# Phase A of a four-phase vision tower: attention scores issued round the row groups, and a new order of work on all four engines

## The chip, the core and the metric

The kernel runs on one core of a Trainium2 chip. The metric is the time of the whole program on the device, in microseconds (us), as the median of several runs. The engines are TensorE (PE in the profile, its weight loads PEld), VectorE (DVE), ScalarE (ACT), GpSimd (POOL) and SyncE (SP), which issues the transfers.

## The reference

64 images of 196 tokens of 192 features pass through four blocks, each added to what came in: a linear-attention block with a gated feed-forward part (after the token embedding), a ternary feed-forward block, a softmax-attention block and a quantized feed-forward block. Only the embedding and the first block are touched here:

```
tokens = patches @ W.T + b                       # h
x      = layernorm(h)                            # x0
latent = silu(rmsnorm(x) @ w_comp)
q,k,v  = split(latent @ w_qkv)                   # 12 heads of 16
q,k    = elu(rope(rmsnorm(q or k))) + 1
gate   = clip(sigmoid(amp * cos(phase) * temperature) * 1.2 - 0.1, 0.05, 0.95)
out    = causal sum over tokens of (q.k) * decay * gate * v, over the same sum without v
x      = x + (rmsnorm(out) @ w_proj) * silu(latent @ w_outgate)
y      = x + (silu(rmsnorm(x) @ w1) * (rmsnorm(x) @ w2)) @ w3
h      = h + y
```

The causal sum has no softmax, so it is computed as masked scores within a chunk of 128 tokens plus a carried state from the chunks before.

## The kernel before, in words

All 12,544 tokens are treated as one row of 49 tiles of 256 tokens, and a tile as two chunks `c` of 128 tokens (lines 30 to 56). Phase A (`phase_a`, from line 225) is a software pipeline written out by hand in the body of each engine. In one iteration a body handles up to four tiles at once: `s0` is embedded and its layernorm statistics are taken; `s1` is projected to the latent, to q, k, v and gates, and its q and k get norm, rotation and features; `s2` goes through attention, the output projection and the residual `x1`; `s3` goes through the feed-forward part and becomes `h_new`, which SP stores. Every engine executes its own body in the order in which it is written, and the engines wait for each other on counting semaphores. `reuse(engine, done, n, bufs)` (line 59) waits until a buffer of an earlier tile is free.

TensorE's order in one iteration (lines 526 to 655) is: embed `s0` (line 539, bank 0), latent of `s1` (548, bank 1), `all_scores` of `s2` chunk 0 (497, banks 4 to 7), `project(0)` of `s1` (503, 504), `all_scores` chunk 1, the state products (564, bank 1), `project(1)`, `attend` chunk 0 (511 and 514), `gate_up` 0 of `s3` (485), `attend` chunk 1, `gate_up` 1, `by_token` (523), `gate_up` 2, transposes of `o` (479), `gate_up` 3, the output projection (617), transposes of `xn`, transposes of the q and k features (632), in the first 35 iterations one small matmul of a threshold search that is carried along for the next phase, the down projection (647), and transposes of `xf`.

The scores of one chunk are 12 products, one a head. Head `4g+j` lies in partitions `32j` to `32j+15` of `qk_t`, so `j` names a row group of the array, and its scores go to bank `4+j`. A float32 product is two instructions, so the page counts 24 for a chunk. The loop has `j` outside and `g` inside:

```
for j in range(4):
    if c: pe.wait_ge(st_masked, (n - 1) * 8 + j + 1)
    for g in range(HG): ... matmul(bank[4 + j][..g..], qk_t[row group j, key g], qk_t[row group j, query g])
    last.then_inc(st_done, 1)
```

VectorE multiplies each bank of scores by the causal mask (line 1044) and so frees it for the other chunk. `attend` sums the masked scores with v (511, rotating over four column groups of the array) and then adds the carried state (514); chunk 0 goes to bank 1 and chunk 1 to bank 0 (`sums_p`, line 330). ScalarE copies these sums out (688), TensorE turns them round, VectorE divides (1122 to 1126) and makes `o_ready`.

VectorE's order (lines 1005 to 1177): the search's counts, `h`, the latent's silu, layernorm statistics, the eight score masks, the state, the mask and bounds of `s1`, the norm of q and k by an iteration of short steps (1078 to 1098) with the two `xn` and two output gates between them, `qk_n`, feed-forward tile 0 (965, 968), the sine parts (1112), division to `o`, feed-forward tile 1, rotation sum (1137), tile 2, features (1145), tile 3, `attn` and `x1` (1157, 1162), the search's decision and `h_new` (1177). GpSimd does the small per-token scalings, the cosine parts (827), the gate polynomial, `v_f`, `x0` (788) and the residual sums `h_x0` (791) and `h_x1` (852).

Of the kernel before, what the change touches and what calls it, by code (L numbers as in the profile page):

```python
# [224 lines left out]
def phase_a(nc, t, dst, bank, sem, stored, quant):  # L225
    with ExitStack() as ctx:
# [103 lines left out]
        sums_p = [bank[1][:, 0:HG * FC], bank[0][:, 0:HG * FC]]  # L330
# [64 lines left out]
        steps_v = Steps(s("steps_on_vector"))  # L395
        prep_d = s("decay_on_vector")
# [77 lines left out]
        def _(pe):  # L474
# [32 lines left out]
            def attend(n, p, c):  # L507

                for g in range(HG):
                    for j in range(4):  # L510
                        pe.matmul(sums_p[c][32 * j:32 * j + 32, g * FC:(g + 1) * FC], v_f[:, p, c, 4 * g + j, :],
                                  scores[:, c, j * HG + g, :], start=(g == 0), stop=False, skip_group_check=True)
                for g in range(HG):
# [12 lines left out]
            def body(s0, s1, s2, s3, early):  # L526
                if s0:
# [13 lines left out]
                    last.then_inc(tok_done, 1)  # L541
                if s3:
# [14 lines left out]
                if s2:  # L557
                    all_scores(*s2, 1)
# [61 lines left out]
                if s0:  # L620
                    n, p = s0
                    pe.wait_ge(xn_ready, n * 2)
                    transpose4(xt_p, xn).then_inc(xt_done, 1)
                if s1:
# [11 lines left out]
                if s3 and early:  # L636

                    pe.wait_ge(quant.counted, s3[0])
                    if s2:
                        pe.wait_ge(attn_ready, s2[0])  # L640
                    pe.matmul(sum_p, quant.ones[:], quant.counts[:], start=True, stop=True).then_inc(quant.summed, 1)
                if s3:
                    n, p = s3
                    pe.wait_ge(gated_ready, n * GJ)
                    for c in range(C):
                        for j in range(GJ):
                            last = pe.matmul(down_p[:, c, :], gated[:, j, c * FC:(c + 1) * FC], w_down[:, j, :],
                                             start=(j == 0), stop=(j == GJ - 1))
                    last.then_inc(down_done, 1)
# [16 lines left out]
        def _(act):  # L666
# [23 lines left out]
            def body(s0, s1, s2, s3):  # L690
# [14 lines left out]
                if s2:  # L705
                    copy_sums(s2[0], 0)
                if s3:
                    tanh_up(s3[0], 0)
                if s2:
                    copy_sums(s2[0], 1)  # L710
                if s3:
                    tanh_up(s3[0], 1)
                if s2:
# [5 lines left out]
                if s2:  # L719
                    act.wait_ge(ot_done, s2[0])  # L720
                    nc.scalar.copy(o_t[:], xt_p).then_inc(ot_copied, 1)
                if s3:
                    tanh_up(s3[0], 2)
# [6 lines left out]
                if s3:  # L730
                    tanh_up(s3[0], 3)
# [11 lines left out]
                if s2:  # L743
                    n, p = s2
                    act.wait_ge(x1_ready, n)
                    for c in range(C):
                        last = nc.scalar.activation(junk[:, 2 + c], x1[:, c, :], ACT.Square, accum_out=x_ms[:, c:c + 1])
                    last.then_inc(x1_squared, 1)
                if s0:
                    n, p = s0  # L750
                    act.wait_ge(xt_done, n)
                    nc.scalar.copy(xn_t[:], xt_p).then_inc(xt_copied, 1)
                if s2:
                    n, p = s2
# [3 lines left out]
                    last.then_inc(xf_ready, 1)  # L758
                if s1:
# [7 lines left out]

                    act.wait_ge(amp_ready, n)
                    nc.scalar.activation(gate[:, 8, :], gate[:, 7, :], ACT.Tanh, scale=half_temp[:, 0:1])\
                        .then_inc(base_tanhed, 1)  # L770
                if s2:
                    act.wait_ge(xft_done, s2[0])
                    nc.scalar.copy(xf_t[:], xt_p).then_inc(xft_copied, 1)  # L773
# [4 lines left out]
        def _(pool):  # L778
            ts, tt = nc.gpsimd.tensor_scalar, nc.gpsimd.tensor_tensor

            def body(s0, s1, s2, s3):
                link = lambda ins: steps_p.link(pool, ins)
                steps_p.begin(pool)
                if s1:
# [6 lines left out]
                    tt(h_x0[:, p], h[:, p], x0[:, p], ALU.add).then_inc(hx0_ready, 1)  # L791
                if s0:
# [10 lines left out]
                    tt(r_both[:, p], rr, r, ALU.mult).then_inc(ln_scaled, 1)  # L803
                f = reso[:].rearrange("p c h f -> p (c h) f")
# [27 lines left out]
                if s1:  # L832
                    cos_part(*s1, 0)
                    cos_part(*s1, 1)
                if s2:
# [5 lines left out]
                if s1:  # L841
                    for q in (2, 1, 0):
                        link(tt(G[6], G[6], G[2], ALU.mult))
                        link(tt(G[6], G[6], G[3 + q], ALU.add))
                if s2:
                    n, p = s2
                    pool.wait_ge(x1_squared, n)
# [3 lines left out]
                    reuse(pool, hn_ready, n)  # L851
                    tt(h_x1[:, p], h_x0[:, p], attn[:], ALU.add).then_inc(hx_ready, 1)
                if s1:
# [3 lines left out]
                    tt(G[7], G[6], G[0], ALU.mult).then_inc(amp_ready, 1)  # L857

# [29 lines left out]
        def _(dve):  # L888
# [73 lines left out]
            def gated_ffn(n, j):  # L962
# [3 lines left out]
                    .then_inc(silu_ready, 1)  # L966
                dve.wait_ge(silu_ready, (n - 1) * GJ + j + 1)
                tt(gated[:, j, :], up_silu[:, j, :], gu_p[j % 2][:, N2:2 * N2], ALU.mult)\  # L968
                    .then_inc(gated_ready, 1)

# [34 lines left out]
            def body(s0, s1, s2, s3, early):  # L1005
                link = lambda ins: steps_v.link(dve, ins)
                steps_v.begin(dve)
                if s3 and not s2:
                    tally(1)
                if s3 and early:  # L1010
# [6 lines left out]
                    last.then_inc(quant.counted, 1)  # L1017
                if s0:
# [3 lines left out]
                    tt(h[:, p], tok_p, b_tok[:].unsqueeze(1).broadcast_to([FC, C, D]), ALU.add).then_inc(h_ready, 1)  # L1022
                if s1:
# [3 lines left out]
                    stt(lat[:], lat_tanh[:], 1.0, lat_p, ALU.add, ALU.mult).then_inc(lat_ready, 1)  # L1027
                if s0:
# [8 lines left out]
                if s2:  # L1037
                    n, p = s2
                    dve.wait_ge(mask_ready, n * 2)
                    for c in range(C):  # L1040

                        for j in range(4):
                            dve.wait_ge(st_done, (n - 1) * 8 + c * 4 + j + 1)
                            tt(scores[:, c, j * HG:(j + 1) * HG, :],  # L1044
                               bank[4 + j][:, 0:HG * FC].rearrange("p (g n) -> p g n", g=HG),
                               mask[:, p, c, :].unsqueeze(1).broadcast_to([FC, HG, FC]), ALU.mult).then_inc(st_masked, 1)
# [9 lines left out]
                    link(stt(held[1], held[0], marks[:, p, 2, 0:1], added[0], ALU.mult, ALU.add))  # L1056
# [3 lines left out]
                if s1:  # L1060


                    n, p = s1
                    dve.wait_ge(rows_loaded[p], landed(n, p, 4))
                    for c in range(C):
                        stt(mask[:, p, c, :], at_query[:, p, c, :], rows_in[:, p, c, ROW - 1:ROW], causal[:],
                            ALU.is_ge, ALU.mult).then_inc(mask_ready, 1)
                    reuse(dve, inner_ready, n * 2, 4)
                    position_of, last_of = rows_in[:, p, :, ROW - 1], at_query[:, p, :, FC - 1]
                    tt(marks[:, p, 0, :], position_of, lane[:], ALU.is_gt)  # L1070
                    tt(marks[:, p, 1, :], position_of, last_of, ALU.is_le)
                    ts(marks[:, p, 2, :], last_of, float(FC - 1), None, ALU.is_gt).then_inc(marked, 1)
                    square_sums(n, 0)
                    steps_v.mark(square_sums(n, 1))
# [4 lines left out]
                    steps_v.mark(ts(qk_i[:], ms.bitcast(I32), 1, None, ALU.logical_shift_right))  # L1079
                if s0:  # L1080
                    norm_x(*s0, 0)
# [1240 lines left out]
```

## Time and profile before

| | |
|---|---|
| median of 3 runs | 3288.17 us (3283.8 to 3289.67) |
| the profiled execution | 3279.58 us, of which the span 3277.8 us |
| busy in the span | PE 92%, PEld 80%, DVE 71%, ACT 43%, POOL 51% |
| first and last start of `h_new` (one each iteration of phase A) | 134.9 and 1674.2 us |

Busy shares are of the whole span; phase A is its first half. The digits of the page's second part are tenths of 40 equal slices of the span. Matmul durations in the trace contain the time that the array needs to deliver, so neighbours overlap: the rate of a block is its length by its count, not the duration of one.

### The profile page before, as it was taken

To read this page: it belongs to the slowest core of one execution; us is meant where nothing else is said; L and a number is where in the kernel's file an instruction comes from. 1 tells how busy PE (TensorE), PEld (TensorE's weight loads), DVE (VectorE), ACT (ScalarE), POOL (GpSimd) and SP (SyncE) were. 2 spreads that over 40 slices of the span, in tenths; PEclk is the share of its full clock that TensorE was granted. 3 is DMA by queue.
4 is the path that set the end of the run, shared out by engine and by line. 5 is a ranking of instruction groups with operands and counts; after the bars stand their busy time and mean duration, and the time that the engine had idled before them with its cause. 6 is when DMAs were issued, how large, how long until landed. Compare 5 with 4: busy or idle time off the path is not lost. (4 is left out here: it accounts for less than half of the span.)

```text
span 3277.8 us, 82705 instructions
## 1 busy us (share of the span) xinstructions
PE 3012.7 (92%) x28414; PEld 2631.1 (80%) x28414; DVE 2316.0 (71%) x6843; ACT 1423.2 (43%) x3547; POOL 1672.5 (51%) x3513
## 2 busy tenths in 40 slices
PE   3899999999999999999969999977999999999996
PEld 3788888888888888787758888866888888888885
DVE  3778787888788776767646666657767776767765
ACT  1333343434343434343323433422655565656654
POOL 3555555555555555555436666643444444444444
PEclk8999999999999999999879999988999999999997
DMA  3111111111111111111011211221111111111110
GB/s 93 31 43 32 41 32 41 32 41 35 39 38 36 44 31 44 30 44 31 12 41 58 65 58 58 65 68 28 29 30 29 29 29 29 29 29 29 29 29 20
DMA packets 254846, 126.75 MB, mean 39 GB/s; under 512 B 139604, under 2 KB 253012, under 8 KB 254676
## 3 DMA queue, kind: packets, MB, share of 16 engines
q1 hardware_dynamic: 254772, 125.80, 15.1%
q8 instruction: 42, 0.69, 0.1%
q14 instruction: 32, 0.26, 0.0%
HBM read 90.26 MB, written 29.04 MB: 36 GB/s over the span
## 5 line engine op out<-in xcount | busy, mean ns | idle before, releaser
L485 PE MATMUL bank<-a_xf_t,a_w_gu 96*128 96x256 f32 x1568 | 379.0, 385 | 7.1 <-ACT a_xf_t L773 0.7
L485 PEld LDWEIGHTS bank<-a_xf_t,a_w_gu 96*128 96x128 f32 x1568 | 284.6, 191 | 51.3 <-DVE a_gated L968 18.5
L1405 ACT ACTIVATE b_gelu<-bank,b_b,b_scale 128x256 f32<-128x256 f32 x294 | 139.2, 569 | 291.6 <-PE bank L1345 291.6
L539 PE MATMUL bank<-a_w_tok,a_pixels 128*128 128x192 f32 x1176 | 205.8, 333 | 34.5 <-DVE keep L954 33.1
L1370 PE MATMUL bank<-b_w_centred,b_gelu 128*128 128x193 f32 x1176 | 207.9, 333 | 27.2 <-DVE b_h_new L1568 14.7
L2223 DVE TENSOR_TENSOR c_v<-bank,c_b_v 64x192 f32<-64x192 f32 x196 | 69.7, 356 | 226.0 <-PE bank L1950 224.1
L539 PEld LDWEIGHTS bank<-a_w_tok,a_pixels 128*128 128x128 f32 x1176 | 194.6, 194 | 39.6 <-DVE keep L954 33.1
L1370 PEld LDWEIGHTS bank<-b_w_centred,b_gelu 128*128 128x128 f32 x1176 | 194.3, 192 | 37.8 <-ACT b_gelu L1405 19.6
L1044 DVE TENSOR_TENSOR a_scores<-bank,a_mask 128x384 f32<-128x384 f32 x392 | 190.9, 548 | 42.8 <-PE bank L497 42.5
L497 PEld LDWEIGHTS bank<-a_qk_t 16*128 16x128 f32 x2352 | 172.7, 188 | 44.4 <-DVE a_scores L1044 25.6
L699 ACT ACTIVATE a_qk_sq<-bank 128x384 f32<-128x384 f32 x98 | 48.1, 491 | 344.4 <-PE bank L504 344.4
L497 PE MATMUL bank<-a_qk_t 16*128 16x128 f32 x2352 | 191.5, 291 | 1.5 <-ACT a_xf_t L773 1.5
L1819 PE MATMUL bank<-c_y_t,c_w_q 96*128 96x128 f32 x1176 | 165.3, 296 | 0.5 <-ACT c_y_t L1991 0.5
L2093 POOL TENSOR_TENSOR c_h_new<-c_o,c_f_hb 128x384 f32<-128x384 f32 x49 | 48.6, 992 | 225.9 <-DVE c_o L2216 225.9
L1819 PEld LDWEIGHTS bank<-c_y_t,c_w_q 96*128 96x128 f32 x1176 | 156.1, 211 | 1.2 <-ACT c_y_t L1991 0.9
L1819 PE MATMUL bank<-c_y_t,c_w_k 96*128 96x128 f32 x1176 | 154.7, 284 | 0.0
L1950 PEld LDWEIGHTS bank<-c_v,c_p_t 128*64 128x64 f32 x2352 | 126.4, 140 | 34.0 <-ACT c_p_t L1998 24.1
L1819 PEld LDWEIGHTS bank<-c_y_t,c_w_k 96*128 96x128 f32 x1176 | 152.4, 201 | 0.0
L1950 PE MATMUL bank<-c_v,c_p_t 128*64 128x34 f32 x2352 | 137.5, 228 | 15.1 <-ACT c_p_t L1998 14.8
L2013 ACT ACTIVATE c_g<-bank,c_cols 128x256 f32<-128x256 f32 x294 | 143.8, 562 | 7.9 <-PE bank L1827 2.2
L827 POOL TENSOR_TENSOR a_qk_c<-a_qk_n,a_rows_in 128x192 f32<-128x192 f32 x196 | 115.6, 620 | 60.3 <-DVE a_qk_n L1100 60.3
L1978 ACT ACTIVATE c_q_t<-bank,c_b_qk 128x128 f32<-128x128 f32 x294 | 86.4, 364 | 133.9 <-PE bank L1819 133.9
(322 smaller groups left out, 8138.4 us busy)
## 6 DMA issues: line engine op xcount, KB each, us to landing
residual<-a_h_new SPq DMA_DIRECT2D x49, 192.0 KB, 2.1
b_h_in<-residual SPq DMA_DIRECT2D x49, 192.0 KB, 2.5
b_h_res<-residual SPq DMA_DIRECT2D x49, 192.0 KB, 2.5
residual<-b_h_new SPq DMA_DIRECT2D x49, 192.0 KB, 1.9
c_h_in<-residual SPq DMA_DIRECT2D x196, 48.0 KB, 2.1
c_h_res<-residual SPq DMA_DIRECT2D x196, 48.0 KB, 2.1
out<-c_h_new SPq DMA_DIRECT2D x196, 48.0 KB, 1.9
a_pixels<-pixels SPq DMA_DIRECT2D x14, 588.0 KB, 4.5
```

What stands on the lines that cost most here:

```text
L485: last = pe.matmul(gu_p[j % 2][:, part * N2:(part + 1) * N2], w_gu[:, k, part, j * 128:(j + 1) * 128], xf_t[:, k, :], start=(k == 0), stop ...
L497: last = pe.matmul(bank[4 + j][:, g * FC:(g + 1) * FC], qk_t[r, p, c, 1, g, :], qk_t[r, p, c, 0, g, :], start=True, stop=True)
L539: last = pe.matmul(tok_p[:, c, :], pixels[:, p, k, c * FC:(c + 1) * FC], w_tok[:, k, :], start=(k == 0), stop=(k == PIX_T - 1))
L827: last = tt(qk_c[:, c, hs, :], qk_n[:, c, hs, :], rows_in[:, p, c, part * DH:(part + 1) * DH].unsqueeze(1) .broadcast_to([FC, H, DH]), ALU ...
L1044: tt(scores[:, c, j * HG:(j + 1) * HG, :], bank[4 + j][:, 0:HG * FC].rearrange("p (g n) -> p g n", g=HG), mask[:, p, c, :].unsqueeze(1).br ...
L1370: last = pe.matmul(down_p[:, c, :], gelu[:, p, j, c * 128:(c + 1) * 128], w2_c[:, j, :], start=(j == 0), stop=(j == HJ - 1))
L1405: nc.scalar.activation(gelu[:, p, j, :], up_p[j], ACT.Gelu_apprx_tanh, bias=b1[:, j:j + 1], scale=scale[:, 0:1]).then_inc(gelu_ready, 1)
L1819: last = pe.matmul(to[:, g_ * 128:(g_ + 1) * 128], w[:, k, g_, :], y_t[:, p, k, :], start=(k == 0), stop=(k == KT - 1))
L1950: last = pe.matmul(o_p[64 * b:64 * b + 64, pair * 34:(pair + 1) * 34], p_t[:, pair, 64 * b:64 * b + 64], v[:, p, b, pair].rearrange("p a b ...
L1978: last = nc.scalar.activation(q_t[:, p, g_, :], q_p[:, g_ * 128:(g_ + 1) * 128], ACT.Identity, bias=b_qk[:, 0, g_:g_ + 1], scale=DH ** -0.5)
L2013: nc.scalar.activation(g[:, p, j, :], up_p[j // 2][:, j % 2 * N2:(j % 2 + 1) * N2], ACT.Gelu, bias=cols[:, 1, j:j + 1], scale=cols[:, 0, j ...
L2223: last = tt(v[rws, p, :, :, o_, 0:DH].rearrange("p b r e -> p (b r) e"), v_p[rws, :].rearrange("p (r e) -> p r e", e=DH), b_v[rws].rearran ...
```

## The change

Nothing of what is computed changes. In the diff:

- `sums_p` swaps its banks: chunk 0's attention sums go to bank 0, the embedding's bank, chunk 1's to bank 1.
- `all_scores` has `g` outside and `j` inside, so successive products go to different row groups; `st_done` of all four comes in the last round.
- TensorE: scores of chunk 0 move ahead of the latent, scores of chunk 1 ahead of `project(0)`. Both score parts of `attend` come after `gate_up` 0, then both state parts (`attend_state`). The down projection (with the search's matmul) moves ahead of the q and k transposes.
- VectorE: mask building of `s1` comes first in the iteration; the masks of scores 0 ahead of the silu, bounds and statistics, those of scores 1 behind them; the second state step is put behind `xn` 0 and the square sums; the tile's `silu` and `gated` steps are split and dealt out; `xn` 1 behind `qk_n`; the second sine part behind `gated` 1; the features behind `x1`.
- ScalarE: both copies of sums behind the tanh of feed-forward tile 0; tanh 2 ahead of the squares of `o`; tanh 3 ahead of the exponentials; the copy of `xn_t` and the squares of `x1` ahead of the inner-feature copies; the `xf` copies ahead of the `qk_t` copies.
- GpSimd: `h_x0` behind the layernorm scales; the gate polynomial ahead of the scales of `o`; `h_x1` ahead of the scales of `x1`, now with a wait for `attn_ready`.

```diff
-        sums_p = [bank[1][:, 0:HG * FC], bank[0][:, 0:HG * FC]]
+        sums_p = [bank[0][:, 0:HG * FC], bank[1][:, 0:HG * FC]]
...
             def all_scores(n, p, c):
 
-                for j in range(4):
-                    if c:
-                        pe.wait_ge(st_masked, (n - 1) * 8 + j + 1)
-                    for g in range(HG):
+                for g in range(HG):
+                    for j in range(4):
+                        if c and g == 0:
+                            pe.wait_ge(st_masked, (n - 1) * 8 + j + 1)
...
-                    last.then_inc(st_done, 1)
+                        if g == HG - 1:
+                            last.then_inc(st_done, 1)
...
                     last.then_inc(tok_done, 1)
+                if s2:
+                    pe.wait_ge(qkt_copied, s2[0] * 4)
+                    reuse(pe, hn_ready, s2[0], 2)
+                    all_scores(*s2, 0)
...
                     last.then_inc(lat_done, 1)
                 if s2:
-                    pe.wait_ge(qkt_copied, s2[0] * 4)
-                    reuse(pe, hn_ready, s2[0], 2)
-                    all_scores(*s2, 0)
+                    all_scores(*s2, 1)
...
                     project(1)
-                if s2:
-
-                    n, p = s2
-                    pe.wait_ge(kv_masked, n)
-                    reuse(pe, state_ready, n, 1)
-                    attend(n, p, 0)
...
-                    pe.wait_ge(st_masked, n * 8)
-                    pe.wait_ge(state_ready, n)
                     if s0:
                         pe.wait_ge(h_ready, s0[0])
+                    pe.wait_ge(st_masked, n * 8)
+                    pe.wait_ge(kv_masked, n)
+                    attend(n, p, 0)
                     attend(n, p, 1)
+                    reuse(pe, state_ready, n, 1)
+                    attend_state(n, p, 0)
+                    pe.wait_ge(state_ready, n)
+                    attend_state(n, p, 1)
...
+                if s2:
+
+                    n, p = s2
+                    pool.wait_ge(attn_ready, n)
+                    reuse(pool, hn_ready, n)
+                    tt(h_x1[:, p], h_x0[:, p], attn[:], ALU.add).then_inc(hx_ready, 1)
+                    pool.wait_ge(x1_squared, n)
+                    link(tt(x_r[:], x_ms[:], eps[:FC, 2, 0:C], ALU.add))
+                    tt(x_r[:], x_r[:], power[:FC, 0:C], ALU.pow).then_inc(xr_ready, 1)
```

## Rows read from the trace of the kernel before

**Rows 1.** The page: busy time by engine, and the clock in 40 slices

```profile
PE 3012.7 (92%) x28414; PEld 2631.1 (80%) x28414; DVE 2316.0 (71%) x6843; ACT 1423.2 (43%) x3547; POOL 1672.5 (51%) x3513
...
PEclk8999999999999999999879999988999999999997
```

**Rows 2.** Line 1177, the last step of each iteration of phase A

```profile
L1177 DVE TENSOR_TENSOR a_h_new<-bank,a_h_x x49: 557/557/559, 134.9 to 1674.2; 128x384 f32<-128x384 f32 x49
```

**Rows 3.** Stretches: length, then busy us of PE, PEld, DVE, ACT, POOL, clock, DMA

```profile
133.00:1180.00 1047.00, 1013.73 (x7865) 856.67 (x7865) 830.79 (x2427) 410.75 (x1257) 588.39 (x1486) 0.99 0.16 38
...
166.90:199.10 32.20, 31.14 (x247) 26.50 (x246) 25.96 (x77) 12.81 (x40) 18.28 (x47) 1.00 0.16 39
297.90:331.30 33.40, 33.00 (x247) 27.15 (x246) 26.19 (x76) 12.79 (x40) 18.34 (x47) 0.95 0.14 36
```

**Rows 4.** TensorE's order of time in one iteration: start us, length us, group

```profile
1206.54 4.14 PE L539 MATMUL bank<-a_w_tok,a_pixels 128*128 128x192 f32 x24 [0.21 <-issue]
1210.52 1.03 PE L548 MATMUL bank<-a_xn_t,a_w_comp 96*128 96x256 f32 x4
1211.48 1.92 PE L497 MATMUL bank<-a_qk_t 16*128 16x128 f32 x24
1213.33 0.99 PE L503 MATMUL bank<-a_w_lat,a_lat 128*128 128x432 f32 x2
...
1214.90 1.92 PE L497 MATMUL bank<-a_qk_t 16*128 16x128 f32 x24
1216.75 1.55 PE L564 MATMUL bank<-a_v_f,a_qk_f 128*128 128x68 f32 x12
...
1218.92 0.81 PE L504 MATMUL bank<-a_w_lat,a_lat 128*128 128x384 f32 x2
1219.66 0.86 PE L511 MATMUL bank<-a_scores,a_v_f 128*32 128x128 f32 x24
1220.45 0.94 PE L514 MATMUL bank<-a_qk_t,a_state 128*128 128x128 f32 x6
1221.22 1.89 PE L485 MATMUL bank<-a_xf_t,a_w_gu 96*128 96x256 f32 x8
1223.04 0.86 PE L511 MATMUL bank<-a_scores,a_v_f 128*32 128x128 f32 x24
...
1226.99 1.90 PE L485 MATMUL bank<-a_xf_t,a_w_gu 96*128 96x256 f32 x8
1229.82 0.64 PE L479 MATMUL bank<-a_ident,a_o 128*96 128x128 f32 x4 [0.92 <-DVE a_o L1126]
1230.60 1.99 PE L485 MATMUL bank<-a_xf_t,a_w_gu 96*128 96x256 f32 x8
...
1235.48 2.77 PE L647 MATMUL bank<-a_w_down,a_gated 128*128 128x192 f32 x16
1238.12 0.64 PE L479 MATMUL bank<-a_ident,a_xf 128*96 128x128 f32 x4
```

**Rows 5.** VectorE's order of time in the same iteration

```profile
1213.21 1.95 DVE L1044 TENSOR_TENSOR a_scores<-bank,a_mask 128x384 f32<-128x384 f32 x4
1215.86 1.95 DVE L1044 TENSOR_TENSOR a_scores<-bank,a_mask 128x384 f32<-128x384 f32 x4 [0.70 <-PE bank L497]
...
1220.52 1.00 DVE L958 TENSOR_REDUCE a_qk_ms<-a_qk_sq 128x24 f32<-128x384 f32 x2
...
1229.14 0.62 DVE L1126 TENSOR_TENSOR a_o<-bank,a_den 128x192 f32<-128x192 f32 x2
...
1234.72 0.56 DVE L1162 TENSOR_TENSOR a_x<-a_x,a_attn 128x384 f32<-128x384 f32 x1
```

**Rows 6.** Durations (min/median/max ns): VectorE's sine parts, then GpSimd's `h_x1`

```profile
L1112 DVE TENSOR_TENSOR a_qk_s<-a_qk_n,a_rows_in x184: 344/608/755, 155.2 to 1620.5; 128x192 f32<-128x192 f32 x184
...
L852 POOL TENSOR_TENSOR a_h_x<-a_h_x,a_attn x47: 993/997/1002, 133.5 to 1629.5; 128x384 f32<-128x384 f32 x47
```

**Rows 7.** Line 497, durations (min/median/max ns) from 1180 to 1640 us

```profile
L497 PE MATMUL bank<-a_qk_t x709: 270/270/577, 1179.8 to 1637.3; 16*128 16x128 f32 x178
```

More of the change, by code:

```diff
@@ L623, in body @@
                     transpose4(xt_p, xn).then_inc(xt_done, 1)
+                if s3:
+                    n, p = s3
+                    pe.wait_ge(gated_ready, n * GJ)
+                    for c in range(C):
+                        for j in range(GJ):
+                            last = pe.matmul(down_p[:, c, :], gated[:, j, c * FC:(c + 1) * FC], w_down[:, j, :],
+                                             start=(j == 0), stop=(j == GJ - 1))
+                    last.then_inc(down_done, 1)
+                if s3 and early:
+                    pe.wait_ge(quant.counted, s3[0])
+                    if s2:
+                        pe.wait_ge(attn_ready, s2[0])
+                    pe.matmul(sum_p, quant.ones[:], quant.counts[:], start=True, stop=True).then_inc(quant.summed, 1)
                 if s1:
@@ L635, in body @@
                             last.then_inc(qkt_done, 1)
[L636 to L649, printed above, removed]
                 if s2:
@@ L729, in body @@
                         nc.scalar.activation(qk_e[:, c], qk_x[:, c], ACT.Exp, bias=minus_one[:, 0:1]).then_inc(exp_ready, 1)
-                if s3:
-                    tanh_up(s3[0], 3)
+                if s0:
+                    n, p = s0
+                    act.wait_ge(xt_done, n)
+                    nc.scalar.copy(xn_t[:], xt_p).then_inc(xt_copied, 1)
+                if s2:
+                    n, p = s2
+                    act.wait_ge(x1_ready, n)
+                    for c in range(C):
+                        last = nc.scalar.activation(junk[:, 2 + c], x1[:, c, :], ACT.Square, accum_out=x_ms[:, c:c + 1])
+                    last.then_inc(x1_squared, 1)
                 if s1:
@@ L834, in body @@
                     cos_part(*s1, 1)
+                if s1:
+                    for q in (2, 1, 0):
+                        link(tt(G[6], G[6], G[2], ALU.mult))
+                        link(tt(G[6], G[6], G[3 + q], ALU.add))
                 if s2:
@@ L841, in body @@
                 if s1:
[L842 to L847, printed above, removed]
-                    link(tt(x_r[:], x_ms[:], eps[:FC, 2, 0:C], ALU.add))
-                    tt(x_r[:], x_r[:], power[:FC, 0:C], ALU.pow).then_inc(xr_ready, 1)
-                    reuse(pool, hn_ready, n)
-                    tt(h_x1[:, p], h_x0[:, p], attn[:], ALU.add).then_inc(hx_ready, 1)
-                if s1:
                     n, p = s1
@@ L969, in gated_ffn, with mask_scores, gate_out, sin_part @@
                     .then_inc(gated_ready, 1)
+            def mask_scores(n, p, c):
+                for j in range(4):
+                    dve.wait_ge(st_done, (n - 1) * 8 + c * 4 + j + 1)
+                    tt(scores[:, c, j * HG:(j + 1) * HG, :],
+                       bank[4 + j][:, 0:HG * FC].rearrange("p (g n) -> p g n", g=HG),
+                       mask[:, p, c, :].unsqueeze(1).broadcast_to([FC, HG, FC]), ALU.mult).then_inc(st_masked, 1)
+            def gate_out(n, p, c):
+                dve.wait_ge(act_read, (n - 1) * 2 + c + 1)
+                stt(out_gate[:, p, c, :], gate_tanh[:, c, :], 1.0, vg_p[c][:, D:2 * D], ALU.add, ALU.mult)\
+                    .then_inc(gate_ready, 1)
+            def sin_part(n, p, c):
+                dve.wait_ge(qkn_ready, (n - 1) * 2 + c + 1)
+                qn = qk_n[:, c].rearrange("p (t h) e -> p t h e", t=2)
+                qs = qk_s[:, c].rearrange("p (t h) e -> p t h e", t=2)
+                for a, b in ((0, 8), (8, 0)):
+                    sin = rows_in[:, p, c, 2 * DH:4 * DH].rearrange("p (t e) -> p t e", t=2)[:, :, a:a + 8]
+                    last = tt(qs[:, :, :, a:a + 8], qn[:, :, :, b:b + 8],
+                              sin.unsqueeze(2).broadcast_to([FC, 2, H, 8]), ALU.mult)
+                last.then_inc(qks_ready, 1)
             N = N_W // 128
@@ L1017, in body @@
                     last.then_inc(quant.counted, 1)
+                if s1:
+                    n, p = s1
+                    dve.wait_ge(rows_loaded[p], landed(n, p, 4))
+                    for c in range(C):
+                        stt(mask[:, p, c, :], at_query[:, p, c, :], rows_in[:, p, c, ROW - 1:ROW], causal[:],
+                            ALU.is_ge, ALU.mult).then_inc(mask_ready, 1)
                 if s0:
@@ L1038, in body @@
                     n, p = s2
[L1039 to L1046, printed above, removed]
+                    mask_scores(n, p, 1)
                     dve.wait_ge(kv_done, n)
@@ L1063, in body @@
                     n, p = s1
[L1064 to L1074, printed above, removed]
                     r, half = qk_r[:, 0, :], qk_r[:, 1, :]
@@ L1122, in body @@
                         last = tt(den[:, 0, of[c]], sums[c][:, :, DH], rows_in[:, p, c, 4 * DH + H:4 * DH + 2 * H], ALU.max)
-                    link(last)
-                    link(nc.vector.reciprocal(den[:, 1, :], den[:, 0, :]))
+                    den_v.link(dve, last)
+                    den_v.mark(nc.vector.reciprocal(den[:, 1, :], den[:, 0, :]))
+                if s3:
+                    silu(s3[0], 1)
+                if s2:
+                    den_v.wait(dve)
                     for c in range(C):
@@ L1131, in body @@
                 if s1:
+                    sin_part(*s1, 1)
+                if s3:
+                    silu(s3[0], 2)
+                    gated_ffn(s3[0], 2)
+                if s1:
                     n, p = s1
@@ L1138, in body @@
                 if s3:
[L1139 to L1146 removed]
+                    silu(s3[0], 3)
                     gated_ffn(s3[0], 3)
```

129 lines of the change are left out of this document (71 added, 58 removed).

## The prediction, written before the changed kernel ran

> **What bounds the kernel now.** I read the page first. TensorE is busy 92% of the span and VectorE 71%, and TensorE's clock is at its upper level, 2.4 GHz, nearly throughout phase A [rows 1]. Phase A makes 49 tiles, the last step of each starting from 134.9 to 1674.2 us [rows 2], 48 intervals of 32.07 us on average. The view by stretches then shows that within phase A TensorE is busy for 1013.7 of 1047 us, 97%, VectorE for 79% and GpSimd for 56% [rows 3]. So an iteration's length is TensorE's own list of work plus the few waits in it, and an edit is worth what it takes from that list, less what new waits it opens. The order of time shows the list [rows 4]: blocks follow each other without a hole, but for 0.92 us until `o` is there (1228.9 to 1229.82) and about 0.3 us ahead of the block at 1230.60, which waits for the second feed-forward tile. The changed order must be judged by VectorE's place in it too, since VectorE makes most of what TensorE waits for.
>
> I place the changed order beside this one, with zero at the end of the embedding, 1206.54 + 4.14 = 1210.68. Times marked + are from there. The old iteration then has its second scores at +4.2, the end of `project(1)` at 1218.92 + 0.81, +9.05, `o` ready at 1229.14 + 0.62, +19.1, and the `xf` transposes at +27.4 [rows 4, 5].
>
> **Scores round the row groups: -2.1 us an iteration.** A chunk's 24 instructions take 1.92 us, 0.08 each, in an order that stays six instructions in a row group [rows 4]. The nearest row with the other order is line 511: also 24 instructions of 128 moving elements, rotating over four column groups, in 0.86 us. A full-array block of the same width (line 514) takes 0.94 us for 6, some 0.12 each after the first. So 1.92 us is between "one after the other" (24 x 0.12 = 2.9) and "four at once" (0.86): the old order already overlaps at the seams between groups. I take 0.86, the row that it is nearest to in kind, and keep 1.4 (two at once) and 2.9 as ends. Each chunk saves 1.06, both 2.1.
>
> **The second scores move up against the masks: +1.0.** VectorE can start masking chunk 0 when all four groups end, at about +0.8, behind `h`. Four masks take 1.95 us and go at 0.47 each [rows 5], so they end at +1.35, +1.8, +2.3 and +2.75. TensorE has done the latent (1.0 us) at +1.8 and starts scores 1, but the fourth group waits for the fourth mask, to +2.8. The block's last matmul then starts at +3.35 instead of +2.4. What is queued behind it is `project(0)`, whose latent silu stands behind the four masks on VectorE and is ready at +3.1, so no further wait. Then `project(0)` +3.55, the state products +5.0, `project(1)` +6.4 to +8.0. That is 1.05 earlier than +9.05: -2.1 and +1.0, as it must be.
>
> **Attention sums together: -0.3.** From the first matmul of `attend` 0 to `gate_up` 0 behind it, 1219.66 to 1221.22, are 1.56 us [rows 4]. The last matmul of a block only delivers for some 0.27 us [rows 7], so the two blocks' own pace is 0.86 + 0.94 less twice 0.27, 1.26; the other 0.3 are holes where the array changes between full and column-tiled work. With both score parts together one entry and one exit less are paid. `gate_up` 0 goes +7.8 to +9.7, the sums +9.7 to +12.7. `gate_up` 1 begins at +12.5, against +13.9 before (1224.6 less 1210.68). In the old place of chunk 0's sums they had to wait for bank 1 only; bank 0 asks for `h`, done at +0.7.
>
> **`o` comes in time: -1.3.** VectorE's run from the second square sum to `o` takes from about 1221.0 to 1229.76, 8.8 us, nearly without idling [rows 5]. In the new order the second square sum can start when `project(1)` ends and ScalarE has squared, +8.0 + 0.5, so +8.55; before, the score masks, state and `s1` mask stood ahead of it. The run loses one `xn` (0.3) and one sine part (0.9) and gains a state step (0.35) and a silu (0.35): 8.3 us, `o` at +16.9. TensorE is done with `gate_up` 2 at about +16.8, so the 0.92 us falls to 0.1 or so, with the refill behind it 1.0 gained; tile 1 is ready at +17.2, when it is wanted, another 0.3. What is late next is the tail.
>
> **The tail: +0.4.** `gate_up` 3 from +17.2, output projection +18.8 to +20.3, `xn` +20.3, and the down projection (2.77 us) +20.6 to +23.4. It needs tile 3, whose silu follows the tanh at +19.5: ready at +20.4, just in time. VectorE then does `attn` (+20.4 to +21.1), `x1` (0.56) and the two feature steps (about 1.05). The new wait for `attn_ready` on GpSimd lets `h_x1` start as soon as `attn` is there, so its 1.0 us lies on top of `x1` and the features; before, it ran when VectorE was idle. What such an overlap costs is seen at the sine parts: 344 ns at least, 755 at most [rows 6]. `x1` has twice the elements, so 0 to 0.8 us; I take 0.4. The Trainium skill (GPSIMD Engine Reference, section 1, Specifications) says that GpSimd's SBUF interfaces are shared with VectorE and contended by VectorE instructions with two SBUF inputs, which `x1` is; the spread in rows 6 agrees, and by that rule the upper end, 0.8, would be nearer. So features at +22.6 and +23.1, squares of `x1` on ScalarE to +23.0, the inner copies to +23.7 and +24.4, `xf` to +25.05. TensorE has the q and k transposes of chunk 0 at +23.7, 0.45 late, chunk 1 at +24.4, `xf` at +25.1. This is +0.4 against a tail without waits. What stands behind these transposes is the next embedding.
>
> **Edits at nothing.** `s1`'s mask building at the head of VectorE's body (0.6 us) lies in its idle time beside the embedding (from about +25 to the next zero), where in the first 35 iterations the search's counts lie too, and still fit. Bounds and statistics stay ahead of masks 1, which have until +6.0. `v_f`, `x0`, and the four `qk_t` copies, now last on ScalarE, end around +28, ahead of the scores. SP's queue: the rows for `s1` are fetched at `o_ready`, now 2 us earlier, and wanted some 12 us later. The search's matmul moves with the down projection; its decision on VectorE still ends some 4 us ahead of the next embedding's end. If one of these covers were gone, it would cost its excess over 1 to 2 us of slack.
>
> **The sum.** -2.1 + 1.0 - 0.3 - 1.3 + 0.4 = -2.3 us an iteration, some 30.0 instead of 32.3 in iterations at full clock. Of 48 intervals the last two are draining and count half: 47 x 2.3 = 108 us. One term goes the other way. A few iterations are longer: rows 3 show one of 33.40 at a mean clock of 0.95, that is with a short stretch at 1.2 GHz, against 32.20. Ahead of such a stretch TensorE does the second scores and the state products, narrow work. In the new order scores 0, the latent and scores 1 with its mask waits lie together from 0 to +3.6. I expect about twice as many such stretches, some 10 more at 1.2 us: +12. Net -96 us: 3279.6 less 96 is 3183.6 for an execution like the profiled one. The median shown is 8.6 above that execution, so I forecast 3192 us.
>
> **Rivals.** (1) Only two row groups run at once, 1.4 us a chunk: the 128-column loads would be the limit, which line 511 with 32 columns doesn't show. +0.5 at scores 0, and 0.4 more behind the masks: 0.9 x 47 = 42, 3235 us. For it: only seams are seen overlapping now; against: nothing there is slower for it. (2) VectorE's tail is the bound: `x1` and the sine parts pay the upper end beside GpSimd, 0.7 us more an iteration, 33 us, 3225 us. Rows 6 speak for it; that in rows 4 TensorE has no hole in its old tail speaks only of the old order. (3) The clock falls once in every iteration behind the new narrow stretch: 1.2 us in 36 further iterations, 43 us, 3235 us. (4) The other side: changing the row group with every instruction serializes them at 0.12, 2.9 us a chunk. Then scores 0 end at +2.9, the masks at +4.9, scores 1 at +7.7, `project(1)` at +12.1, and the chain to `o` and the tail carry 2 us an iteration over the old: +94 us, 3382 us. It decides from about 2.0 us a chunk. Against it: 1.92 us is already under 24 x 0.12, so different groups do overlap. The Trainium skill (TensorEngine Tiling (Array Packing), Key Properties) has it that a change of tiling mode drains the engine but a change of tile alone does not; by it this rival falls, and no row of before rotates row groups here. (5) The change moves waits about and gives nothing, because every saving is returned at VectorE's chain: 3288 us; VectorE's 79% leaves room, so little speaks for it.
>
> **How the numbers follow.** The forecast has 0.52, rivals 1 to 3 have 0.14, 0.11 and 0.09, rival 4 has 0.06, rival 5 0.03, and 0.05 is for a gain over 135 us, where the mask wait and the tail cost nothing. A difference under 0.2%, 6.6 us, can't be told from none here. The first three rivals are all faster than 3282: 0.87 for faster with the last; 0.04 for the same; 0.09 for slower, since the tail, the clock and two groups together can add up too. The range: no mask wait and no tail gives -3.7 x 47 = -174 at the best, of which I take -135, 3153; upwards rivals 1 and 3 with some of 2 give 3256.
>
> **What would show it.** Right: line 497's blocks at about 0.86 us for chunk 0 and 1.6 for chunk 1, with its wait on the masks; line 479's wait for `o` gone; the interval of line 1177's successor near 30. Wrong: blocks of 1.4 us (rival 1), holes of TensorE ahead of the q, k and `xf` transposes over 1 us (rival 2), a clock under 0.97 in the steady stretch (rival 3), blocks over 2 us (rival 4).

## The result, and the profile after

The changed kernel takes 3217.05 us as the median of 4 runs (3208.58 to 3219.63), against 3288.36 us for the kernel before. The ratio is 0.9781, with a 95% interval from 0.9765 to 0.9798: 71 us faster. The forecast was 96 us faster, 3192 us, with a range from 3153 to 3256. The profiled execution took 3208.58 us, of which 3206.8 us are the span, against 3279.58 and 3277.8 before.

The page of the changed kernel, and the last step of each iteration, to be laid beside [rows 1] and [rows 2]:

```profile
PE 2935.8 (92%) x28414; PEld 2571.6 (80%) x28414; DVE 2367.3 (74%) x6843; ACT 1441.0 (45%) x3547; POOL 1698.8 (53%) x3513
...
L1224 DVE TENSOR_TENSOR a_h_new<-bank,a_h_x x49: 545/558/559, 136.3 to 1600.6; 128x384 f32<-128x384 f32 x49
```

The counts are the same, so no work went. TensorE's busy time fell by 77 us, while VectorE's rose by 51 us without one more instruction: some of its steps became longer. Phase A ends 73.6 us earlier (1600.6 against 1674.2 us), which is the whole gain and 2.6 us more.

Two consecutive iterations and the steady stretch, by the view of stretches (length, busy us of PE, PEld, DVE, ACT and POOL, TensorE's clock, DMA), of the changed kernel:

```profile
1030.29:1061.36 31.07, 30.05 (x247) 25.46 (x246) 27.08 (x76) 13.19 (x40) 18.65 (x46) 1.00 0.16 39
1061.36:1091.85 30.49, 29.60 (x246) 25.25 (x244) 27.10 (x77) 13.01 (x40) 18.69 (x46) 1.00 0.16 40
...
170.00:1400.00 1230.00, 1190.57 (x9723) 1009.09 (x9722) 1045.82 (x2949) 521.73 (x1556) 744.58 (x1836) 1.00 0.16 39
```

At full clock two iterations take 61.56 us now, 30.8 each; before, the intervals mostly alternated between 32.12 and 32.48, 32.3 on average. That is 1.5 us each, where the prediction had 2.3. The mean of the first 45 intervals fell by more, from 32.46 to 30.80: before, 8 of the 45 held a stretch at the lower clock, and these cost 0.23 us when spread over all 45; now one does, and it costs 0.04.

TensorE's order of time in an iteration of the changed kernel, the answer to [rows 4] (the embedding ends at 1128.11 + 0.33 = 1128.44, the zero of the prediction's walk):

```profile
1128.11 0.33 PE L545 MATMUL bank<-a_w_tok,a_pixels 128*128 128x192 f32 x1
1128.36 0.95 PE L499 MATMUL bank<-a_qk_t 16*128 16x128 f32 x24
1129.24 1.13 PE L558 MATMUL bank<-a_xn_t,a_w_comp 96*128 96x256 f32 x4
1130.31 1.96 PE L499 MATMUL bank<-a_qk_t 16*128 16x128 f32 x24
...
1135.74 0.81 PE L507 MATMUL bank<-a_w_lat,a_lat 128*128 128x384 f32 x2
...
1138.20 1.52 PE L514 MATMUL bank<-a_scores,a_v_f 128*32 128x128 f32 x48
1139.65 1.60 PE L520 MATMUL bank<-a_qk_t,a_state 128*128 128x128 f32 x12
...
1145.83 0.64 PE L481 MATMUL bank<-a_ident,a_o 128*96 128x128 f32 x4 [0.45 <-DVE a_o L1169]
...
1149.77 2.77 PE L635 MATMUL bank<-a_w_down,a_gated 128*128 128x192 f32 x16
1153.09 1.56 PE L652 MATMUL bank<-a_ident,a_qk_f 128*128 128x128 f32 x12 [0.56 <-ACT a_qk_f L753]
1154.49 0.62 PE L481 MATMUL bank<-a_ident,a_xf 128*96 128x128 f32 x4
```

Read it beside the walk. Scores 0 take 0.95 us, 1.92 before. Scores 1 take 1.96 us, though the same 24 instructions: they begin at +1.87, and VectorE's four masks of chunk 0, which free their banks, end only at 1131.28, +2.84:

```profile
1129.33 1.95 DVE L987 TENSOR_TENSOR a_scores<-bank,a_mask 128x384 f32<-128x384 f32 x4 [0.30 <-PE bank L499]
```

`project(1)` ends at +8.1 (forecast +8.0). The wait for `o` is 0.45 us and not 0.1, and a new one of 0.56 us stands ahead of the q and k transposes. `xf` begins at +26.05, forecast +25.1, before +27.4.

VectorE's and GpSimd's order of time at two places of the same iteration tell why VectorE is busier, first at the state step, then behind `x1`:

```profile
1135.78 1.00 DVE L1104 SCALAR_TENSOR_TENSOR a_state<-a_state,a_marks,a_kv 128x204 f32<-128x204 f32 x1
...
1150.31 0.56 DVE L1203 TENSOR_TENSOR a_x<-a_x,a_attn 128x384 f32<-128x384 f32 x1
1150.79 1.82 DVE L1209 SCALAR_TENSOR_TENSOR a_qk_f<-a_qk_e,a_qk_x 128x384 f32<-128x384 f32 x2
...
1135.55 1.00 POOL L809 TENSOR_TENSOR a_h_x<-a_h,a_x 128x384 f32<-128x384 f32 x1
...
1150.36 1.37 POOL L861 TENSOR_TENSOR a_h_x<-a_h_x,a_attn 128x384 f32<-128x384 f32 x1 [1.53 <-DVE a_attn L1198]
```

The state step took 0.43 us before and takes 1.00 us beside `h_x0`. The two feature steps took 1.06 us and take 1.82 beside `h_x1`, which itself grows from 1.00 to 1.37 us [rows 6]. So it is in all iterations but one for the state step, which once had its 0.43 us; durations (min/median/max ns) of the first state step, of `x1` and of `h_x1`, from 170 to 1520 us:

```profile
L1104 DVE SCALAR_TENSOR_TENSOR a_state<-a_state,a_marks,a_kv x44: 432/996/1000, 180.1 to 1505.3; 128x204 f32<-128x204 f32 x44
L1203 DVE TENSOR_TENSOR a_x<-a_x,a_attn x44: 557/558/559, 194.7 to 1519.8; 128x384 f32<-128x384 f32 x44
L861 POOL TENSOR_TENSOR a_h_x<-a_h_x,a_attn x44: 1287/1330/1375, 194.8 to 1519.9; 128x384 f32<-128x384 f32 x44
```

`x1` begins 0.05 us ahead of `h_x1` and keeps its time, and GpSimd's addition is the longer one; the state and feature steps begin while GpSimd is at work and are the longer ones. Steps of one kind show both in the kernel before: a sine part that began just ahead of a cosine part took 0.35 us while the cosine part took 0.73 (0.59 at most where no sine part overlapped it), and the next sine part, begun inside a cosine part, took 0.70:

```profile
1226.77 0.35 DVE L1112 TENSOR_TENSOR a_qk_s<-a_qk_n,a_rows_in 128x192 f32<-128x192 f32 x1
1226.78 0.73 POOL L827 TENSOR_TENSOR a_qk_c<-a_qk_n,a_rows_in 128x192 f32<-128x192 f32 x1
1227.04 0.70 DVE L1112 TENSOR_TENSOR a_qk_s<-a_qk_n,a_rows_in 128x192 f32<-128x192 f32 x1
```

### The profile page after: what moved, and what is told of

Same layout as the page of the kernel before. It is cut to its first block and busy times, and to the rows that moved or that the text cites. A ratio compares the mean times of both kernels' runs of the same rounds, so it can differ in the third digit from the quotient of the medians.

```text
span 3206.8 us, 82769 instructions
## 1 busy us (share of the span) xinstructions
PE 2935.8 (92%) x28414; PEld 2571.6 (80%) x28414; DVE 2367.3 (74%) x6843; ACT 1441.0 (45%) x3547; POOL 1698.8 (53%) x3513
## 5 line engine op out<-in xcount | busy, mean ns | idle before, releaser
L689 ACT ACTIVATE a_up_tanh<-bank 128x256 f32<-128x256 f32 x196 | 75.5, 385 | 260.6 <-PE bank L487 260.6
L1997 PE MATMUL bank<-c_v,c_p_t 128*64 128x34 f32 x2352 | 138.2, 228 | 17.3 <-ACT c_p_t L2045 17.1
L499 PE MATMUL bank<-a_qk_t 16*128 16x128 f32 x2352 | 145.3, 297 | 5.2 <-ACT a_qk_t L776 4.4
L499 PEld LDWEIGHTS bank<-a_qk_t 16*128 16x128 f32 x2352 | 109.7, 188 | 49.0 <-issue 26.2
```

Of the source, the lines that this page charges most:

```text
L499: last = pe.matmul(bank[4 + j][:, g * FC:(g + 1) * FC], qk_t[r, p, c, 1, g, :], qk_t[r, p, c, 0, g, :], start=True, stop=True)
L689: nc.scalar.activation(up_tanh[:, j, :], gu_p[j % 2][:, 0:N2], ACT.Tanh, scale=0.5)\
L1997: last = pe.matmul(o_p[64 * b:64 * b + 64, pair * 34:(pair + 1) * 34], p_t[:, pair, 64 * b:64 * b + 64], v[:, p, b, pair].rearrange("p a b ...
```

## The experiments

**The rotation by itself, and all but the rotation.** The first is the kernel before with the new loops of `all_scores`; the second is the changed kernel with the old ones:

```diff
-                for j in range(4):
-                    if c: ... wait for bank 4 + j
-                    for g in range(HG):
+                for g in range(HG):
+                    for j in range(4):
+                        if c and g == 0: ... wait for bank 4 + j
```

> The kernel before with only the loops of the scores turned (g outside, j inside). Theory A (the place of the masks decides): each block falls from 1.92 to about 0.9 us of matmul time, but all four groups' scores now come at the end of a block, so VectorE's masks of chunk 1 end as late as before; only the state products come some 0.3 us earlier and the interval of phase A falls by 0.3 to 0.5 us, 14 to 24 us in all (ratio 0.993 to 0.996). Theory B (TensorE's list alone decides): 2.1 us of matmul time less the mask wait, over 1 us an interval, 50 us or more (ratio under 0.986).

> The changed kernel with the old loops of the scores (j outside). Theory A: chunk 0's block is 1.06 us longer and moves everything behind it, while chunk 1's block loses its wait for masks and so costs little more; the interval rises by about 1.0 us, 47 us in all: 3264 us (ratio to before 0.993). Theory B: both blocks' 1.06 us are on the path, 2.1 us an interval, 3316 us, slower than before.

Measured: the rotation alone 3254.5 us, ratio 0.9913 (0.9897 to 0.9930); the changed kernel without it 3275.2 us, ratio 0.9976 (0.9965 to 0.9987). The medians hold two things. At full clock the interval with the rotation alone is 31.53 and 31.99 us in turn, 0.5 less than before; without the rotation 31.06 and 31.68, 0.6 more than in the changed kernel. So the rotation is worth 0.5 to 0.6 us an interval in either order, though two blocks of 0.95 us instead of 1.92 are 1.9 us less of instructions, and the new order is worth the other 0.9. Theory A has the mechanism; its 0.3 to 0.5 us for the first kernel fits the interval, though the ratio came out below its range of 0.993 to 0.996, and its 1.0 for the second was too much. Theory B is out for both. The other thing is the clock:

```profile
170.00:1400.00 1230.00, 1195.48 (x9380) 977.36 (x9378) 967.37 (x2843) 487.23 (x1492) 703.65 (x1770) 0.98 0.16 38
```

```profile
170.00:1400.00 1230.00, 1205.51 (x9340) 1035.76 (x9339) 996.48 (x2840) 501.79 (x1508) 721.88 (x1770) 0.98 0.16 38
```

These are the same stretch of the steady part, first with the rotation alone, then without it. Both are at a mean clock of 0.98, where the changed kernel is at 1.00 and the kernel before at 0.99. With the rotation alone 15 of 45 intervals have a fall, which cost 10 us in all, as much as the 8 falls before. Without the rotation 17 falls cost 31 us, against 2 us for the one of the changed kernel; so the 0.6 us an interval at full clock (26 us in 45) is only about half of the 58 us by which it is behind.

**GpSimd's two additions back.** `hx1_late` puts `h_x1` behind the scales of `x1`; `both_moved` also puts `h_x0` back ahead of the layernorm scales:

```diff
-                    pool.wait_ge(attn_ready, n)
-                    reuse(pool, hn_ready, n)
-                    tt(h_x1[:, p], h_x0[:, p], attn[:], ALU.add).then_inc(hx_ready, 1)
                     pool.wait_ge(x1_squared, n)
                     link(tt(x_r[:], x_ms[:], eps[:FC, 2, 0:C], ALU.add))
                     tt(x_r[:], x_r[:], power[:FC, 0:C], ALU.pow).then_inc(xr_ready, 1)
+                    reuse(pool, hn_ready, n)
+                    tt(h_x1[:, p], h_x0[:, p], attn[:], ALU.add).then_inc(hx_ready, 1)
```

> The changed kernel with GpSimd's h_x1 back behind the scales of x1. In the changed kernel the first feature step took 1.36 us on VectorE beside h_x1, 0.55 alone. Theory A (the two contend and this step is on the path to the q and k transposes): the step is back at 0.55 us, TensorE's 0.5 us hole ahead of the transposes is gone, the interval falls by 0.5 us, 24 us in all: 3193 us. Theory B (the tail is bound by ScalarE's squares and copies anyway): under 0.1 us an interval, 3213 to 3217 us.

> As hx1_late, and GpSimd's h_x0 back ahead of the layernorm scales. In the changed kernel the first state step took 1.00 us on VectorE beside h_x0, 0.43 before. Theory A (this delays the second square sum and with it o, for which TensorE waits 0.45 us): o comes 0.35 us earlier, the interval falls by 0.35 us beyond hx1_late, 16 us: 3177 us. Theory B (the square sums wait for ScalarE's squares, which end 0.3 us after the state step's old end): 0 to 0.1 us beyond hx1_late.

Measured: 3241.4 us, ratio 0.9883 (0.9855 to 0.9910), and 3220.9 us, ratio 0.9811 (0.9795 to 0.9828). Neither is faster than the changed kernel, and the first is 24 us slower: the times of both theories (3193 or 3213 to 3217 us for the first, 3177 us by theory A for the second) were missed. Yet at full clock both do what theory A said. The intervals are 29.83 and 30.43 us in `hx1_late`, 0.65 less than in the changed kernel, and the feature steps are short again (busy us and mean ns of one, from the groups by line of `hx1_late`):

```profile
L1208 DVE SCALAR_TENSOR_TENSOR a_qk_f<-a_qk_e,a_qk_x 128x384 f32<-128x384 f32 x86 | 43.8, 551 | 0.0
```

In `both_moved` intervals of 29.48 and 30.1 us occur, another 0.35 less; the first state step is back at 0.43 us, and TensorE's wait for `o` is gone but for 4 waits of 0.2 us at most in 1350 us. What took it back stands in the clock column: 21 of 45 intervals have a fall in `hx1_late` and 26 in `both_moved`, which cost 56 and 61 us. Stretches of `both_moved`: behind the embedding, the one after it, the rest of that iteration, then an interval with a short fall and one with none:

```profile
574.90:577.96 3.06, 3.06 (x41) 2.21 (x44) 2.76 (x7) 0.38 (x1) 1.36 (x2) 1.00 0.55 136
577.96:588.20 10.24, 10.24 (x41) 7.09 (x38) 4.78 (x17) 1.70 (x7) 2.39 (x7) 0.50 0.00 0
588.20:600.00 11.80, 11.56 (x107) 9.90 (x106) 10.91 (x37) 4.25 (x15) 8.23 (x26) 1.00 0.07 19
639.50:671.20 31.70, 31.51 (x248) 26.30 (x252) 26.50 (x76) 12.86 (x39) 18.43 (x48) 0.95 0.17 41
671.20:700.70 29.50, 29.39 (x248) 25.16 (x245) 26.27 (x76) 12.87 (x39) 17.40 (x46) 1.00 0.15 38
...
170.00:1400.00 1230.00, 1223.33 (x9657) 1026.58 (x9656) 1005.69 (x2922) 505.82 (x1535) 707.07 (x1818) 0.96 0.16 39
```

For 10.24 us from 577.96 on TensorE runs at 0.50, that is 1.2 GHz, and gets only 41 matmuls done, as many as in the 3.06 us ahead. Such an interval is 35 us long, one with a short fall 31.7 and one with none 29.5. The fall comes right behind scores 0, the latent and scores 1:

```profile
574.76 0.95 PE L499 MATMUL bank<-a_qk_t 16*128 16x128 f32 x24
575.64 1.13 PE L558 MATMUL bank<-a_xn_t,a_w_comp 96*128 96x256 f32 x4
576.70 1.68 PE L499 MATMUL bank<-a_qk_t 16*128 16x128 f32 x14
```

Nearly all falls of the steady part of `hx1_late` and `both_moved` begin 3 to 4.2 us behind the end of an embedding. Before the change they began some 7 us behind it, behind the second scores and the state products; with the rotation alone 6.3 to 7.0 us, without the rotation 3.0 to 5.2 us. So the place of the falls moves with that of the narrow work.

**Filling the wait.** `both_moved` with the latent made twice, the first time into unused columns:

```diff
                     pe.wait_ge(xt_copied, n)
+                    if s2:
+                        for k in range(KT):
+                            pe.matmul(bank[1][:LAT, N2:2 * N2], w_comp[:, k, :], xn_t[:, k, :],
+                                      start=(k == 0), stop=(k == KT - 1))
                     for k in range(KT):
```

> both_moved, where TensorE makes the latent twice, the first time into unused columns of the same bank: 0.86 us of full-array work in the place in which TensorE otherwise waits for the masks ahead of scores 1. At full clock the interval should stay within 0.2 us of both_moved's 29.8. Theory A (idling in the stretch behind the embedding is what lets the clock fall): falls are rare, 3160 to 3175 us. Theory B (the narrow scores make it fall, waits or not): as many falls as both_moved, 3220 us or a little more.

Measured: 3153.8 us, ratio 0.9607 (0.9591 to 0.9623). It does more work than `both_moved` and is 67 us faster. Its stretches and its order of time at the same place:

```profile
584.00:587.10 3.10, 3.10 (x47) 2.49 (x47) 2.50 (x5) 0.38 (x1) 0.80 (x1) 1.00 0.27 67
587.10:597.00 9.90, 9.90 (x109) 7.82 (x105) 9.26 (x35) 3.20 (x11) 5.20 (x18) 1.00 0.00 0
...
170.00:1400.00 1230.00, 1223.69 (x10258) 1050.83 (x10256) 1050.75 (x3044) 530.37 (x1610) 745.92 (x1904) 1.00 0.17 40
```

```profile
583.79 0.95 PE L499 MATMUL bank<-a_qk_t 16*128 16x128 f32 x24
584.67 1.13 PE L559 MATMUL bank<-a_xn_t,a_w_comp 96*128 96x256 f32 x4
585.64 1.03 PE L562 MATMUL bank<-a_xn_t,a_w_comp 96*128 96x256 f32 x4
586.60 1.10 PE L499 MATMUL bank<-a_qk_t 16*128 16x128 f32 x24
```

Scores 1 now take 1.10 us instead of being spread by the wait, and behind the place where `both_moved` fell to 0.50 the clock stays 1.00. The intervals are 29.47 and 30.06 us throughout, those of `both_moved` at full clock: that the falls come by the length of the interval alone is out, and so is theory B. The time is 6 us under theory A's range. Theory A holds in that the scores, as narrow as before, stand there without a fall once the wait is filled. The filling is full-array work too, so whether the wait's idling or the lack of such work beside the scores let the clock fall, this run can't tell. The PE column couldn't have shown this: it says busy throughout in both kernels, since the tails of matmuls cover the holes between them.

**The wait gone.** `split_embed` is the changed kernel with scores 0 between the two chunks of the embedding; `split_both` has GpSimd's two moves as well:

```diff
-                    for c in range(C): ... embed chunk c
-                    last.then_inc(tok_done, 1)
+                    embed(p, 0)
                 if s2:
                     pe.wait_ge(qkt_copied, s2[0] * 4)
                     reuse(pe, hn_ready, s2[0], 2)
                     all_scores(*s2, 0)
+                if s0:
+                    embed(s0[1], 1).then_inc(tok_done, 1)
...
+                if s2: ... mask_scores(*s2, 0)
                 if s0: ... tt(h[:, p], tok_p, b_tok ...)
-                if s2: ... mask_scores(*s2, 0)
```

> The changed kernel with scores 0 put between the two chunks of the embedding, and VectorE's four masks of chunk 0 ahead of h; so these masks are made while TensorE embeds chunk 1. Theory A (scores 1 waits some 1 us for the masks, on the path; and the clock falls behind the narrow stretch of scores, latent and mask waits): the wait is gone, the interval at full clock falls from 30.8 to 29.9 us, and the clock falls rarely since the scores of chunk 0 stand between two halves of full-array work: some 3172 us. Theory B (the wait is paid elsewhere, at o or in the tail, and whether the clock falls is a matter of the interval alone): the interval at full clock stays over 30.4 us, the clock falls in half of the iterations: 3217 us or more.

> As split_embed, with h_x1 and h_x0 on GpSimd moved as in both_moved. Theory A: 29.8 us at full clock less 0.9, 28.9 us, with few falls of the clock; 3115 to 3135 us. Theory B on the clock (it falls by the interval, as in both_moved): 28.9 + 1.3 us, 3170 to 3185 us.

Measured: 3180.6 us, ratio 0.9696 (0.9675 to 0.9717), and 3120.0 us, ratio 0.9505 (0.9490 to 0.9521). The last beats both kernels: 164 us faster than before (3283.8 us in this comparison), and by its ratio of 0.9505 beside the changed kernel's 0.9781 another 2.8% under that. Its order of time around the embedding and two intervals:

```profile
1149.90 2.19 PE L507 MATMUL bank<-a_w_tok,a_pixels 128*128 128x192 f32 x12
1152.02 0.95 PE L499 MATMUL bank<-a_qk_t 16*128 16x128 f32 x24
1152.90 2.22 PE L507 MATMUL bank<-a_w_tok,a_pixels 128*128 128x192 f32 x12
1154.96 1.03 PE L563 MATMUL bank<-a_xn_t,a_w_comp 96*128 96x256 f32 x4
1155.92 0.95 PE L499 MATMUL bank<-a_qk_t 16*128 16x128 f32 x24
```

```profile
1128.00:1157.00 29.00, 28.75 (x243) 24.32 (x243) 22.47 (x69) 12.86 (x39) 17.91 (x46) 1.00 0.18 42
```

Both score blocks take 0.95 us. The intervals are 28.88 and 29.17 us, as theory A had them, and the clock stays 1.00. In `split_embed` they are 30.1 and 30.41: 0.5 less than in the changed kernel, not 0.9. There VectorE's two long steps beside GpSimd are still in the path, and part of what scores 1 gained is waited for later: the wait for `o` is 0.66 us, where it was 0.45, and the 0.56 us ahead of the q and k transposes stay. Theory B is out; theory A was 0.4 us too high for that kernel, and its 3172 us 9 us too low.

**The attention sums apart.** The changed kernel with each state part directly behind its score part:

```diff
                     attend(n, p, 0)
-                    attend(n, p, 1)
                     reuse(pe, state_ready, n, 1)
                     attend_state(n, p, 0)
+                    attend(n, p, 1)
                     pe.wait_ge(state_ready, n)
                     attend_state(n, p, 1)
```

> The changed kernel with the attention sums in the order scores part 0, state part 0, scores part 1, state part 1, in the same place. Theory A (the prediction's term): two more changes between full and column-tiled work, 0.25 to 0.3 us an interval, 12 to 14 us: 3230 us. Theory B (TensorE waits 0.45 us for o behind this, and that wait swallows it): no change at full clock.

Measured: 3216.5 us, ratio 0.9793 (0.9777 to 0.9809), and intervals of 30.47 and 31.07 us, those of the changed kernel. TensorE's block of sums takes 3.23 us instead of 2.89, and the wait for `o` is gone. Theory B: the joined sums save nothing while TensorE waits for `o` behind them. This kernel, too, has one fall of the clock in 45 intervals.

## Why the prediction came out as it did

- **Scores round the row groups.** A block of 24 is 0.95 us, forecast 0.86: the four groups run at once. Rivals 1 (1.4 us) and 4 (2.9 us) are out. As terms of the sum, -2.1 and the mask wait's +1.0 should have left 1.1 us; the two experiments show 0.5 to 0.6 us in the interval. In the run without the rotation `project(1)` ends 0.93 us later than in the changed kernel, but nothing waits for `o`, and its transposes begin only 0.56 us later: what is missing is lost at the wait for `o`.
- **The mask wait.** Forecast 1.0 us, measured 1.96 less 0.95, 1.0 us, at the forecast place.
- **Attention sums together.** The -0.3 exists in TensorE's list (3.23 us apart, 2.89 together), and `sums_apart` shows that the interval does not have it. This term should have been 0 once `o` was late.
- **`o` in time: the first step that failed.** `o` came at +17.3, not +16.9, and TensorE waited 0.45 us. The new order has the layernorm scales ahead of `h_x0` on GpSimd, and the walk never asked what `h_x0` would meet in its new place: it lies on the state step, 1.00 us instead of 0.43, and the second square sum begins at +9.0, not +8.55. `both_moved`, where the state step is short, has next to no wait for `o`. From the square sum to `o` the run took 8.3 us, as forecast, but one of its parts was misread: the sine part of chunk 0 lies wholly beside the cosine parts and takes 1.38 us (0.70 and 0.75 a step), and both parts took 1.84 before, with two of the four steps free, so leaving one out took away 0.46 us and not 0.9; the other steps made up for it.
- **The tail: mechanism right, place and size off.** GpSimd's `h_x1` contends as said, but `x1` kept its 0.56 us and the features paid 0.8 us, the upper end. TensorE's hole ahead of the q and k transposes is 0.56 us, forecast 0.45, behind a start that was 0.7 us late. Taking `h_x1` away gave 0.65 us an interval at full clock. The Trainium skill (GPSIMD Engine Reference, section 1, Specifications) states contention for VectorE instructions with two SBUF inputs. The trace agrees for the features and the state step, and shows that not each such instruction pays: `x1`, which began first, kept its 0.56 us in all 44 iterations, and it was GpSimd's step that grew, to 1.29 to 1.37 us. Rival 2 came true in part: its 3225 us lie nearer to the measured 3217 than the forecast's 3192, and a contended step did pay the upper end, though it was not `x1`, and TensorE's hole stayed under the 1 us that was to be its sign.
- **The clock: wrong sign.** Forecast +12 us for more falls; the profiled execution has one fall in 45 intervals where it had 8, and gained about 9 us by it (10.3 us of loss before, 1.7 now). Rival 3 is out, with a clock of 1.00 in the steady stretch. The place was right: the narrow stretch from 0 to +3.6 us does let the clock fall, as `hx1_late` and `both_moved` show with a fall in about every second interval. Why the changed kernel, with the same stretch, escapes it, and 0.65 us an interval less does not, stays open: among kernels with this stretch the falls come and go with the length of the interval (`sums_apart`, with the changed kernel's interval, has one as well), but no run varied that alone.
- **The sum.** Forecast 2.3 us an interval at full clock, 108 us in 47, and measured 1.5, 66 us in 45: 42 us too much. The clock gave 9 us where 12 were to be lost, 21 us the other way. Some 1 us was lost at both ends of phase A and 2.6 us behind it. Together: 96 forecast, 71 measured. That the median came within 25 us is in part luck, by two misses of opposite sign; with the clock as forecast it would have been some 46 us off.

## What to carry to other kernels

When a step moves on GpSimd, write down which VectorE step with two SBUF inputs it will lie beside; here two such moves cost 1.0 us an interval at full clock, which two short edits take back. Put independent narrow matmuls between halves of full-array work, so that the engine that has to free their banks works meanwhile; here that took out the wait, and the falls of the clock went too. And before calling a schedule worse, compare intervals at full clock and the clock column apart: `hx1_late` is 24 us slower than the changed kernel and is nevertheless part of the fastest kernel here.

## What the runs showed of the hardware

- Four row groups with 16 rows and 128 columns each run at nearly the pace of four column groups: 24 float32 instructions in 0.95 us (0.86 for the column groups), against 1.92 us with six in a row in one group.
- TensorE's clock went to 1.2 GHz behind some 3 us of scores, latent and mask waits, though TensorE counts as busy throughout. A second latent of about 1 us, useless full-array work in that place, kept it at 2.4 GHz and made the kernel 67 us faster.
- A VectorE step beside a GpSimd addition of 384 elements: 1.00 instead of 0.43 us (state), 1.82 instead of 1.06 us (features), 0.56 as ever (`x1`). The steps that paid began inside the addition; `x1` began 0.05 us ahead of it, and the addition took 1.33 us instead of 1.00.
